# Splitting the second expert products from the fourth expert of the first half on

**Trace summary.** How to read it: one execution, slowest core, us unless ns; L and a number is a source line. 1 busy time by engine, 2 the same in 40 slices (tenths; PEclk the granted TensorE clock), 3 DMA queues, 4 the chain that set the end, 5 groups by cost and what they waited for, 6 DMA issues and landing times.

```text
span 192.3 us, 3218 instructions
## 1 busy us (share of the span) xinstructions
PE 179.5 (93%) x1266; PEld 118.8 (62%) x1266; DVE 101.9 (53%) x173; ACT 118.3 (62%) x177; POOL 76.8 (40%) x64
## 2 busy tenths in 40 slices
PE   6999999998789999998998999899999999999991
PEld 3269766775557655445463556356676888888880
DVE  1569333984784156566000710071528979976673
ACT  3525844237716442223987398736669899999980
POOL 8304219389502020002533263328632939433222
PEclk9999999999997999999999999999999999999999
DMA  5996000000000000580000000000000086000001
GB/s 137 332 390 280 3 0 3 0 0 5 0 5 0 0 0 0 145 296 2 0 0 3 0 0 0 5 0 0 0 0 3 3 260 233 2 0 3 0 0 55
DMA packets 5647, 10.41 MB, mean 54 GB/s; under 512 B 1264, under 2 KB 1648, under 8 KB 5376
## 3 DMA queue, kind: packets, MB, share of 16 engines
q1 hardware_dynamic: 5216, 10.12, 15.3%
q10 hardware_dynamic: 416, 0.08, 0.2%
HBM read 9.65 MB, written 0.56 MB: 53 GB/s over the span
## 4 chain that ended last, share of the span: by engine, by line
PE 77%; POOL 8%; issue 6%; DVE 4%; ACT 4%; DVEq 0%; POOLq 0%; ACTq 0%
PE PS L1122 10%; PE PS L1102 8%; PE PS L1103 7%; PE PS L1106 7%; PE PS L1130 4%; PE PS L1127 4%; PE PS L1128 4%; PE PS L810 3%; PE PS L982 3%; PE PS L1057 3%; POOL pairs L321 2%; PE PS L865 2%; PE PS L833 2%; PE PS L1075 2%; POOL w1l L306 2%
## 5 line engine op out<-in xcount | busy, mean ns | idle before, releaser
L477 ACT ACTIVATE room<-PS,b_sb 128x512 f32<-128x512 f32 x64 | 43.6, 687 | 33.8 <-PE PS L1106 32.9
L329 POOL TENSOR_TENSOR x_sb<-x_sb,room 128x512 f32<-128x512 f32 x15 | 22.5, 1503 | 53.1 <-DVE room L736 53.1
L727 DVE TENSOR_TENSOR Gl<-room,Gh 128x512 fp32r<-128x512 f32 x32 | 29.3, 930 | 10.8 <-ACT Gh L426 10.6
L1102 PE MATMUL PS<-x2h,w1h 128*128 128x512 f32 x64 | 32.8, 513 | 2.3 <-ACT room L477 2.3
L1122 PE MATMUL PS<-room,w_sb 128*128 128x512 f32 x64 | 32.1, 593 | 0.0
L1103 PE MATMUL PS<-x2h,w1l 128*128 128x512 f32 x64 | 25.2, 394 | 0.0
L1106 PE MATMUL PS<-x2l,w1h 128*128 128x512 f32 x64 | 25.2, 394 | 0.0
L639 DVE TENSOR_REDUCE nmx<-PS 128x4 f32<-128x1024 f32 x16 | 19.3, 1222 | 10.6 <-PE PS L982 8.3
L667 DVE RECIPROCAL att<-PS 128x256 f32<-128x256 f32 x4 | 7.0, 1758 | 30.1 <-PE PS L1075 30.1
L1102 PEld LDWEIGHTS PS<-x2h,w1h 128*128 128x128 f32 x64 | 12.2, 190 | 14.6 <-issue 10.6
L426 ACT ACTIVATE Gh<-room 128x512 fp32r<-128x512 f32 x32 | 20.3, 633 | 1.0
(11 more groups left out here) (124 smaller groups left out, 269.4 us busy)
## 6 DMA issues: line engine op xcount, KB each, us to landing
room<-comb_rows SPq DMA_DIRECT2D x16, 256.0 KB, 4.9
w1raw<-w SPq DMA_DIRECT2D x8, 256.0 KB, 5.1
w_sb<-w SPq DMA_DIRECT2D x2, 1024.0 KB, 9.3
x_sb<-x SPq DMA_DIRECT2D x2, 256.0 KB, 3.2
out<-x_sb SPq DMA_DIRECT2D x2, 256.0 KB, 4.3
attw_sb<-attw SPq DMA_DIRECT2D x1, 320.0 KB, 5.2
cst<-consts SPq DMA_DIRECT2D x1, 228.5 KB, 4.9
convw_sb<-convw ACTq DMA_DIRECT2D x1, 80.0 KB, 3.2
```

Of the source, the lines that this page charges most:

```text
L329: nc.gpsimd.tensor_tensor(t2[:, cols(p)], t2[:, cols(p)], part[:, s, :], ALU.add).then_inc(acc_done, 1)
L477: nc.scalar.activation(G[:, n % GR, :], PS[:, U_BANK[n % 2], :], ACT.Gelu, bias=b1_sb[:, c:c + 1])\
L727: nc.vector.tensor_tensor(Gl[:, n % GR, :], G[:, n % GR, :], Gh[:, n % GR, :].bitcast(f32), ALU.subtract)\
L1102: mm(o, w1h[e][:, ms], x2h[:, cols(p)], start=True, stop=False)
```

**Timings so far.**

| | before |
|---|---|
| time, median of 3 runs | 194.45 us (194.44 to 194.94) |
| the profiled execution | 194.09 us, span 192.3 us |
| TensorE (PE) busy | 179.5 us (93%) |
| VectorE (DVE) busy | 101.9 us (53%) |
| ScalarE (ACT) busy | 118.3 us (62%) |
| GpSimd (POOL) busy | 76.8 us (40%) |
| granted TensorE clock, mean | 0.991 |

**Computes.**

```python
t = t + _L1_attn_ref(_ln_t(t), Wk, Wq, Wv)
t = t + _L1_ffn_ref(_ln_t(t), gate_w, w1, b1, w2, b2)
...
gate_logits = x_flat @ gate_w.T
topk_vals, topk_idx = jax.lax.top_k(gate_logits, K)      # K = 2
topk_w = jax.nn.softmax(topk_vals, axis=-1)
comb = jnp.zeros((T, E)).at[jnp.arange(T)[:, None], topk_idx].add(topk_w)
for e in range(E):                                       # E = 8
    h = jax.nn.gelu(x_flat @ w1[e].T + b1[e], approximate=False)   # 128 -> 512
    y = h @ w2[e].T + b2[e]                                        # 512 -> 128
    out = out + comb[:, e:e + 1] * y
```

**Modification.** The unsplit f32 form of `down` now ends at step 11 (`SPLIT0` is 12, not 32): from the first half's fourth expert on, `down` is three fp32r passes. The cast of the gelu is VectorE's in steps 12 to 23 and ScalarE's from 24 on. The high and low parts of the second weights are formed in steps 0 to 8, starting with expert 3, instead of 26 to 43. For the room this takes, the high parts of the second weights lie where the raw first weights were, queries, keys, maxima, padded values and probabilities have a tile for each half, and the probabilities of the second half have two buffers instead of four. Scores move from steps 14 and 22 to 15 and 23; `LAGS` holds the second products back to steps 12, 16, 20 and 24, three or four at once; `WEIGH_LAG` is 9. In VectorE's order the routing of a step now stands before that step's cast and difference.

```diff
+W2_ORDER = [3, 4, 5, 6, 7, 0, 1, 2]
...
-        w1raw = [sb(f"w1raw{e}", [128, HID]) for e in range(E)]
+        with ExitStack() as early:
+            w1raw = [early.enter_context(nc.sbuf_tensor(f"w1raw{e}", [128, HID], f32)) for e in range(E)]
+        w2h = [sb(f"w2h{e}", [128, HID], f32r) for e in range(E)]
...
+        shared_probs = sb("shared_probs", [128, 2, 4, 2, TOK])
...
-        LAGS = [1] * 9 + [2] + [3] * (MT * VISITS - 10)
+        LAGS = [1] * 9 + [2, 3, 4, 2, 3, 4] + [5, 2, 3, 4] * 2 + [5, 2] + [3] * (MT * VISITS - 25)
         STEPS = MT * VISITS
-        WEIGH_LAG = 8
+        WEIGH_LAG = 9
...
-        SCORES, ATTENDS = {11: 4, 14: 5, 19: 6, 22: 7}, {16: 2, 24: 3}
+        SCORES, ATTENDS = {11: 4, 15: 5, 19: 6, 23: 7}, {16: 2, 24: 3}
...
-        SPLIT0 = MT * E
-        HIGH_W2 = {26: 0, 27: 1, 29: 2, 30: 3, 31: 4, 33: 5, 34: 6, 35: 7}
-        LOW_W2 = {27: 0, 28: 1, 30: 2, 31: 3, 37: 4, 39: 5, 41: 6, 43: 7}
+        SPLIT0, ACT_HIGH = 3 * MT, 24
+        HIGH_W2 = {n: e for n, e in enumerate(W2_ORDER)}
+        LOW_W2 = {n + 1: e for n, e in enumerate(W2_ORDER)}
+
+        def high_engine(n):
+            return "dve" if n < ACT_HIGH else "act"
...
         def downs(n):
 
-            lag = [LAGS[k] - (k - 1 in SCORES) for k in (n - 1, n) if k >= 0]
-            done = [max(0, k + 1 - l) for k, l in zip((n - 1, n)[-len(lag):], lag)]
-            return range(done[0] if n else 0, done[-1])
+            return range(max(0, n - LAGS[n - 1]) if n else 0, n + 1 - LAGS[n])
...
             def exps(u, s):
...
                 if u >= 4:
-                    act.wait_ge(pv_done, u - 3)
-                    act.wait_ge(sums_done, u - 3)
+                    act.wait_ge(pv_done, u - 1)
+                    act.wait_ge(sums_done, u - 1)
...
             def gelu(n):
...
-                if n >= GR:
-                    act.wait_ge(down_done, n - GR + 1)
+                k = n - GR
+                if 0 <= k < SPLIT0:
+                    act.wait_ge(down_done, k + 1)
+                if k >= SPLIT0:
+                    act.wait_ge(g_low, k - SPLIT0 + 1)
...
-                if n >= SPLIT0:
+                if n >= ACT_HIGH:
                     high_gelu(n)
...
+            def high_gelu(n):
+
+                dve.wait_ge(gelu_done, n + 1)
+                if n == SPLIT0:
+                    dve.wait_ge(pv_done, 4)
+                    dve.wait_ge(sums_done, 4)
+                if n >= SPLIT0 + GR:
+                    dve.wait_ge(down_done, n - GR + 1)
+                nc.vector.tensor_copy(Gh[:, n % GR, :], G[:, n % GR, :]).then_inc(g_high["dve"], 1)
...
-                if n >= SPLIT0:
-                    low_gelu(n)
                 for p in range(NHALF):
                     g = n - GATING[p]
...
+                if SPLIT0 <= n < ACT_HIGH:
+                    high_gelu(n)
+                if n >= SPLIT0:
+                    low_gelu(n)
```

More of the change, by code:

```diff
@@ L116, in hybrid_program @@
         att = sb("att", [128, 2, TOK])
-        with ExitStack() as early:
[L119 to L130, removed]
+        other_kT = [sb(f"other_kT{g}", [128, HALF]) for g in range(2)]
+        other_qT = [sb(f"other_qT{g}", [128, HALF]) for g in range(2)]
+        other_nmx = sb("other_nmx", [128, 2, TILES, 128])
+        other_vpad = sb("other_vpad", [128, TILES, HEADS, 32])
+        shared_probs = sb("shared_probs", [128, 2, 4, 2, TOK])
+        pairs = sb("pairs", [128, 2, 4, TOK])
+        with ExitStack() as early:
+            first_probs = early.enter_context(nc.sbuf_tensor("first_probs", [128, 2, 4, 2, TOK], f32))
+            first_nmx = early.enter_context(nc.sbuf_tensor("first_nmx", [128, 2, TILES, 128], f32))
+            first_vpad = early.enter_context(nc.sbuf_tensor("first_vpad", [128, TILES, HEADS, 32], f32))
+            first_kT = [early.enter_context(nc.sbuf_tensor(f"first_kT{g}", [128, HALF], f32)) for g in range(2)]
+            first_qT = [early.enter_context(nc.sbuf_tensor(f"first_qT{g}", [128, HALF], f32)) for g in range(2)]
         Gh = sb("Gh", [128, GR, HALF], f32r)
         Gl = sb("Gl", [128, GR, HALF], f32r)
+        w2l = [sb(f"w2l{e}", [128, HID], f32r) for e in range(E)]
+        nmx, vpad = (first_nmx, other_nmx), (first_vpad, other_vpad)
+        kT, qT = (first_kT, other_kT), (first_qT, other_qT)
         PS = ctx.enter_context(nc.psum_tensor("PS", [128, 8, 512], f32))
@@ L171, in hybrid_program @@
         w2h_ready, w2l_ready = sem("w2h_ready"), sem("w2l_ready")
-        g_high, g_low = sem("g_high"), sem("g_low")
+        g_high = {name: sem(f"g_high_{name}") for name in ("act", "dve")}
+        g_low = sem("g_low")
         up_done, gelu_done, down_done = sem("up_done"), sem("gelu_done"), sem("down_done")
@@ L217, in hybrid_program, with high_count, part_of, probs_of @@
         G_LOGITS, G_ORDER, G_EXP, G_WEIGHTS, G_ROWS = 0, 1, 2, 2, 4
-        SPLIT0 = MT * E
-        HIGH_W2 = {26: 0, 27: 1, 29: 2, 30: 3, 31: 4, 33: 5, 34: 6, 35: 7}
-        LOW_W2 = {27: 0, 28: 1, 30: 2, 31: 3, 37: 4, 39: 5, 41: 6, 43: 7}
-        def downs(n):
-            lag = [LAGS[k] - (k - 1 in SCORES) for k in (n - 1, n) if k >= 0]
-            done = [max(0, k + 1 - l) for k, l in zip((n - 1, n)[-len(lag):], lag)]
-            return range(done[0] if n else 0, done[-1])
+        SPLIT0, ACT_HIGH = 3 * MT, 24
[3 more added lines that the diff above has]
+            return "dve" if n < ACT_HIGH else "act"
+        def high_count(n):
+            return sum(high_engine(k) == high_engine(n) for k in range(SPLIT0, n + 1))
+        def downs(n):
+            return range(max(0, n - LAGS[n - 1]) if n else 0, n + 1 - LAGS[n])
+        def part_of(tiles, g, rows, c):
+            p = c.start // HALF
+            return tiles[p][g][rows, c.start - p * HALF:c.stop - p * HALF]
+        def probs_of(u):
+            return (first_probs if u < 2 else shared_probs)[:, u % 2]
         def norm_tiles(n):
@@ L243, in weigh_visit @@
             for k in range(VISITS):
-                if n == MT * k + WEIGH_LAG + (k == E) - (k > E):
+                if n == MT * k + WEIGH_LAG - 2 * (k > E):
                     return k
@@ L293, in _ @@
             nc.gpsimd.memset(euler[:, :], float(np.exp(1.0))).then_inc(powers, 1)
-            nc.gpsimd.memset(vpad[:, :, :, :], 0.0).then_inc(vzero, 1)
-            nc.gpsimd.memset(nmx[:, :, :, :], 0.0).then_inc(vzero, 1)
+            for p in range(NHALF):
+                nc.gpsimd.memset(vpad[p][:, :, :, :], 0.0).then_inc(vzero, 1)
+                nc.gpsimd.memset(nmx[p][:, :, :, :], 0.0).then_inc(vzero, 1)
             for q in range(WQ - 1):
@@ L309, in low_weights2 @@
             def low_weights2(e):
-                pool.wait_ge(w2h_ready, e + 1)
+                pool.wait_ge(w2h_ready, W2_ORDER.index(e) + 1)
+                if e == W2_ORDER[0]:
+                    pool.wait_ge(pv_done, 4)
+                    pool.wait_ge(sums_done, 4)
                 nc.gpsimd.tensor_tensor(w2l[e][:, :], w2_sb[:, e, :], w2h[e][:, :].bitcast(f32), ALU.subtract)\
@@ L320, in pair @@
                     pool.wait_ge(sums_done, u - 1)
-                nc.gpsimd.tensor_tensor(pairs[:, u % 2, j, :], probs[:, u % 4, j, 0, :], probs[:, u % 4, j, 1, :],
+                nc.gpsimd.tensor_tensor(pairs[:, u % 2, j, :], probs_of(u)[:, j, 0, :], probs_of(u)[:, j, 1, :],
                                         ALU.add).then_inc(paired, 1)
@@ L371, in _ @@
                     low_weights2(LOW_W2[n])
-                if n >= WEIGH_LAG and n % MT == 0:
-                    k = (n - WEIGH_LAG) // MT
-                    accumulate(k, k % 2, k // E)
+                for k in range(VISITS - 2):
+                    if n == MT * k + WEIGH_LAG - (k >= E):
+                        accumulate(k, k % 2, k // E)
             accumulate(VISITS - 2, 0, 1)
@@ L418, in high_weights2 @@
                 act.wait_ge(w2_in[e // (E // 2)], 16)
-                if e == 0:
-                    act.wait_ge(pv_done, 8)
+                act.wait_ge(w1l_ready, e + 1)
                 nc.scalar.activation(w2h[e][:, :], w2_sb[:, e, :], ACT.Copy).then_inc(w2h_ready, 1)
@@ L425, in high_gelu @@
                 act.wait_ge(gelu_done, n + 1)
-                nc.scalar.activation(Gh[:, n % GR, :], G[:, n % GR, :], ACT.Copy).then_inc(g_high, 1)
+                act.wait_ge(down_done, n - GR + 1)
+                nc.scalar.activation(Gh[:, n % GR, :], G[:, n % GR, :], ACT.Copy)\
+                    .then_inc(g_high["act"], 1)
             def heads_out(n, src, c):
@@ L431, in heads_out @@
                 if n % 2 == 0:
-                    nc.scalar.activation(kT[g][:, c], src, ACT.Copy).then_inc(act_kq_ready, 1)
+                    nc.scalar.activation(part_of(kT, g, slice(None), c), src, ACT.Copy).then_inc(act_kq_ready, 1)
                 else:
-                    nc.scalar.activation(qT[g][:, c], src, ACT.Identity, bias=row16).then_inc(act_kq_ready, 1)
```

(52 more changed lines are left out.)

4 lines of the change are left out of this document (2 added, 2 removed).

**Effect.** Change in run time: -1.5%.

| | before | after |
|---|---|---|
| time, median | 194.44 us (194.15 to 194.94, 4 runs) | 190.37 us (190.16 to 191.56, 4 runs) |
| ratio, 95% interval | 1 | 0.9854 (0.9808 to 0.9901) |
| span of the profiled execution | 192.3 us | 188.6 us |
| from the marker (below) to the end | 103.90 us | 101.05 us |

By the medians the kernel is 4.1 us faster, by the ratio 2.8 us (1.9 to 3.7 us, 194.44 us times one less the ratio); 3.4 us had been forecast. In the later comparison on another chip the medians were 194.21 and 190.21 us, and the lowest executions, 192.55 and 189.92 us, differ by 2.6 us.

What follows compares the result with a forecast made beforehand. The prediction took TensorE to set the pace. 3.4 us from shorter products plus 1.5 us of idle time less 1.5 us for VectorE made 3.4 us faster: 191.0 us, range 189.4 to 193.3 us.

Steps and rivals of the forecast that it cites:

- The shorter products: Second products of steps 12 to 31 on TensorE: 20 times 0.86 less 0.69 us, 3.4 us saved, all on the path.
- Idle time won back: TensorE waits 2.3 us for gelus around steps 11 to 22; second products held back by new lags recover 1.5 us.
- The routing order: Routing ahead of the differences in VectorE's order costs VectorE no work: 0 us.
- nine tenths busy from step 12 on: TensorE sets the pace: the page's slices show it nine tenths busy or more from step 12 to the end.
- VectorE's charge: Steps 12 to 23: cast and difference take 1.45 us against TensorE's 1.38 us; 1.5 us charged for differences slowed beside GpSimd.
- its way to the other side: VectorE needs 1.93 us a step, 0.5 us over TensorE's for 12 steps: 6.6 us, ending near 196 us; slower had 0.10.
- The warning that casts and differences may stretch: On VectorE beside GpSimd, the difference may keep 0.93 us and casts stretch alike to 1.0 us.

Runs made afterwards that it cites:

- the later comparison on another chip: Kernel after, unchanged, beside the kernel after with plain products put back in steps 12 to 31, on one chip: 190.21 us and 190.65 us.
- a kernel with the same first 60 us as before: The kernel before with the routing put ahead of the difference in VectorE's order of a step: 192.55 us, ratio 0.9969.

**Why the prediction was right, and where its terms were not.**

**The main cause.** The change is faster by two things, of which the less conspicuous one is the larger. Counted from TensorE's transposes of step 10 to the end, the kernel before took 103.90 us and the kernel after 101.05 us. With the split of steps 12 to 31 undone and all else of the change kept it took 101.84 us. So 2.06 us come from the rest of the change, above all the order of the work, and only 0.8 us from the split (0.44 us by the medians of the two on one chip). Of the 2.06 us, moving the routing ahead of the differences alone (in the kernel before) gave 0.62 us, by one trace of each (the times alone do not show it); the other 1.44 us belong to what is left of the change without the split. The waits point to the new lags and score steps: the gaps of 1.04 us that TensorE twice spent on a gelu are gone (ScalarE gives none for 4.5 us there, for two exponentials and two loads of its function table of 1.28 us each), and one of 0.60 us for the attention's result has come, which makes 1.48 us. The early second weights were not taken apart from them.

**The shorter products: 3.4 us forecast, 3.2 us measured, 0.8 us kept.** The prediction took 0.86 us less 0.69 us for each of 20 second products, all of it on the path. The traces have 0.16 to 0.17 us for each, so the size was right. But the split kernel has three waits that the same kernel with plain products has not, which open gaps of 0.44, 1.12 and 0.57 us between TensorE's matmuls: for VectorE's cast, for its difference, and for GpSimd's root for the norm. That is 2.1 us; 0.3 us more are spread and not attributed. The third is no cause of its own: a second trace of the same kernel had no wait for the root and took the same time behind step 10 (101.00 us), as TensorE then lost most of the 0.57 us a few matmuls later to VectorE's work on the normed tokens.

**Idle time won back: 1.5 us forecast, 2.1 us measured.** The prediction counted 1.5 us back from the waits for the gelu; they gave 1.48 us net. The routing order, for which 0 us had been written, gave 0.62 us more. That term was mis-sized: it was put at nothing because a new order "costs VectorE no work", but work on an engine is not what a new order saves. TensorE waited 0.41 us for the routing weights at step 36, and a wait list of before would have named it. That TensorE was nine tenths busy from step 12 on was not quite read off the page either: the slices at 101 and 120 us have 8, and in them lie the two waits for the gelu.

**VectorE's charge: 1.5 us forecast, gaps of 1.56 us measured, for a wrong reason.** The prediction held that cast (0.76 us) and difference (0.69 us) would nearly fill a step of 1.38 us. Alone, the cast takes 0.41 to 0.43 us; the row of 0.76 us had been taken while GpSimd ran a difference (136.36 to 137.64 us in the trace before, the cast from 137.16 us), and the 0.93 us for a difference beside GpSimd was a mean of 32, of 0.68 to 1.78 us each. In steps 12 to 23 of the kernel after the mean cast took 0.51 us and the mean difference 1.10 us (VectorE's groups from 95.5 to 122.8 us):

```profile
L769 DVE TENSOR_TENSOR Gl<-room,Gh 128x512 fp32r<-128x512 f32 x12 | 13.2, 1102 | 0.4
L764 DVE CAST Gh<-room 128x512 fp32r<-128x512 f32 x12 | 6.2, 514 | 9.6 <-ACT room L507 9.6
```

Together that is 1.6 us a step, more than 1.38 us, and yet VectorE was seldom late. For a step took 2.4 us there (from the cast of step 12 at 95.9 us to that of step 23 at 122.1 us), as TensorE had scores, sums and values besides. The prediction named these and then compared with 1.38 us all the same; this is why its way to the other side, 6.6 us for a VectorE that needs 1.93 us a step, didn't come. With the cast and difference VectorE is late once, when three of GpSimd's additions follow each other at step 19: cast and difference then took 1.52 and 1.65 us. With two of these additions taken out, both were back at 0.42 and 0.69 us, TensorE's two waits were gone, and the kernel took 0.63 us less behind step 10 although TensorE had four products more. The warning that casts and differences may stretch was right in kind, but it reaches single instructions: 1 of 12 casts (to 1.52 us) and 5 of 12 differences (to 1.65 to 1.73 us).

The one that starts second pays. The cast that started at 110.94 us, under a GpSimd addition, ended 0.28 us after that addition did (at 112.17 us); the difference of 109.35 us, also under an addition, 0.56 us after it. But the cast of 108.90 us, which had started before the addition of 109.06 us, took 0.41 us as ever. The Trainium skill has it so: the page "SBUF — State Buffer", section "Who interferes with whom", calls the pair of ports that VectorE shares with GpSimd "an exclusive lock", which, for a cast that uses both ports, the one that issues first keeps for its whole instruction. The trace agrees.

**Adding the terms.** The prediction summed its terms as if each stood alone. With the old lags, score steps and weighing lag, but the split, the kernel took 195.36 us, 1.3% more than before by the ratio. So the 0.8 us of the split hold only on the new order. Shorter products shorten what TensorE has to do while ScalarE works: the two gelu waits grew from 0.89 us to 1.21 and 1.36 us. The largest wait there, 2.59 us for a root that stood behind an addition in GpSimd's queue, came from how the old weighing step met the new place of the norm's variance. As an estimate, without that accident, and if nothing took its place, the split would have paid some 0.5 us over the kernel before with the routing moved (102.8 us against 103.28 us).

**The total.** 2.85 us lie behind step 10. The other 0.85 us of the two profiled spans lie ahead of it, where TensorE does the same matmuls: the profiled execution of before ran at 0.57 of the full clock from 60 to 64 us, that of after at 0.51 from 15 to 18.5 us, a kernel with the same first 60 us as before had neither, and one with the change's schedule and plain products had the stretch at 60 to 64 us again. The medians differ by 4.0 to 4.1 us, the ratio makes it 2.8 us, the lowest executions 2.6 us. So the medians hold about 1.2 us that the change's own steps do not explain, and the granted clock does: on one chip the three executions of before with a mean clock of 0.997 or more took 192.55 to 192.65 us, the four of after with 0.996 or more 189.92 to 190.31 us, 2.6 us apart by their medians. Why more executions of before than of after had a lower clock, and whether the change has a part in that, was not settled. What the change does behind step 10 is 2.85 us; the forecast of 3.4 us is 0.5 us over it, and within the interval of the ratio (1.9 to 3.7 us). That it came so near is in part luck: the 0.6 us for the routing order, put at nothing, and the 0.6 us more that the split's waits cost than was charged cancel.

**What to carry to other kernels.**

When the engine that sets the pace gets faster, look for the waits that its old work hid: a saving of 3.2 us kept 0.8 us here, and the order that filled the waits was worth more than the shorter products. Take the price of a VectorE instruction from a row where GpSimd was still, look separately for the places where it starts under one of GpSimd's, and compare it with the time that a step takes with all of TensorE's work in it. And compare kernels from a common marker in their traces: in two kernels, two traces of one kernel each agreed within 0.05 us behind it, where single executions differed by over 3 us.

**What the runs showed of the hardware.**

- A cast of 128x512 from f32 to fp32r on VectorE took 0.41 to 0.43 us alone, a difference of the same shape 0.69 us. The Trainium skill, page "VectorE: DVE Perf Modes", section "Mode 2×_2P — use both read ports for one tensor", says that an f32 operation with one source can run at twice the rate and one with two tensors cannot. These two durations agree in kind: their ratio is 1.6, and no run here separates a fixed part from the rate.
- The stretching goes both ways: GpSimd's pair additions took 1.27 us on average where VectorE had nothing to cast (plain products), and 1.48 us in the kernel after.
- The idle time that the profile writes before a matmul was 0.15 to 0.17 us less than the gap between the starts, less one pass of 0.23 us: at 107.40 us, 0.44 against 0.60 us. Waits cost TensorE that much more than their rows say.
- The granted clock fell to 0.5 (1.2 of 2.4 GHz) at 15 us in one execution, after TensorE had been fully busy from 10 us on, and at 60 us in two others of different kernels, 2.6 us after TensorE had waited 0.86 us for VectorE. The same busy stretch and the same wait stand in the five traces whose clock fell in neither place.
- A load of ScalarE's function table took 1.28 us. The kernels load one before two exponentials and one before the next gelu, so that the two exponentials, 1.94 us, keep it from the gelus for 4.5 us.
